# The turn of the fourth weight part ahead of the turn of x of tile 0 in a one-layer RWKV tower

### Which function is being tuned?

```python
h = patchify(x) @ W.T + b            # 36 patches of 768 values each, to 256
h = concat([cls_token, h]) + pos_enc # 37 tokens an image
h = h + mixing(layernorm(h))         # RWKV time mixing: Wk, Wv, Wr, a scan over tokens, Wo
x = layernorm(h)

def fp4_linear(x, w):                # blocks of 16 along the last dim, both operands
    xq, wq = fp4_quant_dequant(x), fp4_quant_dequant(w)
    return einsum('bsk,nk->bsn', xq, wq)

gate = fp4_linear(x, w_gate)         # 704 x 256
y = fp4_linear(x, w_up)              # 704 x 256
h = h + fp4_linear(silu(gate) * y, w_down)   # 256 x 704
```

### What was edited?

PE turns weight part 3 before x of tile 0, where it turned it behind. ScalarE's list, the banks and all semaphores stay.

```diff
             turn_weights(2)
             mix_out(1)
             mix_out(2)
+            turn_weights(3)
             turn_x(0)
-            turn_weights(3)
             gate_up(0, 0)
             gate_up(0, 1)
             gate_up(0, 2)
```

### What did one profiled run look like?

How to read it: one execution, slowest core, us unless ns; L and a number is a source line. 1 busy time by engine, 2 the same in 40 slices (tenths; PEclk the granted TensorE clock), 3 DMA queues, 4 the chain that set the end, 5 groups by cost and what they waited for, 6 DMA issues and landing times.

```text
span 63.1 us, 1047 instructions; the slowest of 8 cores (61.9 to 63.1 us)
## 1 busy us (share of the span) xinstructions
PE 54.3 (86%) x292; PEld 38.6 (61%) x292; DVE 50.3 (80%) x151; ACT 36.7 (58%) x90; POOL 39.5 (63%) x79
## 2 busy tenths in 40 slices
PE   0799949899989995989969799979999999999910
PEld 0799938668866793768765533434467278766800
DVE  0046699985999999999999999999999999894210
ACT  0745935014069989999089886793472956643100
POOL 5602068096699589838989998139989949516000
PEclk9999999999999999999999999999999999999999
DMA  0796999999983000000000000000000000002021
GB/s 0 167 197 171 329 253 260 319 333 366 320 302 145 7 10 5 5 5 0 0 0 0 0 0 0 0 0 0 0 0 0 10 0 0 0 0 72 5 74 42
DMA packets 2277, 5.36 MB, mean 85 GB/s; under 512 B 424, under 2 KB 992, under 8 KB 2144
## 3 DMA queue, kind: packets, MB, share of 16 engines
q1 hardware_dynamic: 2048, 5.26, 28.8%
q10 hardware_dynamic: 224, 0.04, 0.4%
HBM read 5.00 MB, written 0.30 MB: 84 GB/s over the span
## 4 chain that ended last, share of the span: by engine, by line
DVE 44%; PE 16%; ACT 10%; DMA 9%; POOL 8%; issue 7%; SPq 1%; DVEq 0%; ACTq 0%
DMA gu_nat<-in_w_gate_up 9%; DVE bank L686 5%; PE bank L1023 4%; DVE bank L696 4%; ACT q_abs L541 3%; DVE gu_nat L702 3%; PE bank L1044 3%; DVE q_abs L710 3%; DVE mixed L769 3%; DVE hid L702 3%; PE bank L1145 3%; DVE hid L832 3%; PE bank L1149 2%; DVE q_scale L336 2%; ACT xt L490 2%
## 5 line engine op out<-in xcount | busy, mean ns | idle before, releaser
L1088 PE MATMUL bank<-gu_full,x_full 128*111 128x512 f32 (+3 forms) x24 | 10.1, 563 | 0.5 <-ACT x_full L550 0.5
L997 PE MATMUL bank<-ident 128*128 128x128 f32 x42 | 7.2, 348 | 2.0 <-POOL cst L351 2.0
L1023 PE MATMUL bank<-w_t,patch_t 128*111 128x256 f32 (+2 forms) x36 | 8.4, 384 | 0.3 <-DMA patch_t<-in_patches 0.3
L997 PEld LDWEIGHTS bank<-ident 128*128 128x128 f32 x42 | 7.0, 261 | 2.1 <-POOL cst L351 2.0
L1088 PEld LDWEIGHTS bank<-gu_full,x_full 128*111 128x111 f32 (+1 forms) x24 | 4.1, 180 | 5.6 <-issue 4.3
L1044 PE MATMUL bank<-mixed,att_t 128*128 128x111 f32 (+1 forms) x48 | 7.2, 303 | 0.2 <-issue 0.2
L1044 PEld LDWEIGHTS bank<-mixed,att_t 128*128 128x128 f32 x48 | 6.6, 190 | 1.2 <-issue 1.1
L1023 PEld LDWEIGHTS bank<-w_t,patch_t 128*111 128x111 f32 (+2 forms) x36 | 5.8, 166 | 2.4 <-DMA patch_t<-in_patches 0.5
L329 POOL TENSOR_TENSOR gu_nat<-gu_nat,q_scale 128x768 f32<-128x768 f32 (+1 forms) x4 | 5.5, 1384 | 2.0 <-DVE gu_nat L729 1.9
L541 ACT ACTIVATE q_abs<-gu_nat 128x768 bf16<-128x768 f32 (+1 forms) x4 | 3.2, 789 | 5.5 <-DVE gu_nat L702 5.5
L1145 PE MATMUL bank<-dn_t,h_dqt 128*111 128x256 f32 (+3 forms) x24 | 6.1, 383 | 0.0
(11 more groups left out here) (106 smaller groups left out, 126.7 us busy)
## 6 DMA issues: line engine op xcount, KB each, us to landing
gu_nat<-in_w_gate_up SPq DMA_DIRECT2D x3, 384.0 KB, 6.4
att_t<-in_w_mix SPq DMA_DIRECT2D x1, 1024.0 KB, 13.3
w_t<-in_w_embed SPq DMA_DIRECT2D x2, 384.0 KB, 8.6
dn_nat<-in_w_down SPq DMA_DIRECT2D x1, 704.0 KB, 14.4
patch_t<-in_patches SPq DMA_DIRECT2D x1, 363.0 KB, 10.1
patch_t<-in_patches SPq DMA_DIRECT2D x1, 333.0 KB, 8.7
gu_nat<-in_w_gate_up SPq DMA_DIRECT2D x1, 256.0 KB, 3.2
patch_t<-in_patches SPq DMA_DIRECT2D x1, 192.0 KB, 10.5
```

What stands on the lines that cost most here:

```text
L997: nc.tensor.matmul(banks[bank][:, 0:P], ident[:, :], ident[:, :], start=True, stop=True)
L1023: last = nc.tensor.matmul(ps[0:n, 0:C], patch_t[:, at:at + n], w_t[:, c, :], start=False, stop=(c == FC - 1))
L1088: last = nc.tensor.matmul(both(ps[0:n, 0:2 * cn]), x_full[:, j, k, 0:n], both(gu_full[:, k, :])[:, :, c0:c0 + cn], start=(k == 0), stop=(k ...
```

### How fast was the old version?

| | before |
|---|---|
| time, median of 3 runs | 64.99 us (64.87 to 65.08) |
| the profiled execution: its own time, and its span on the slowest core | 64.96 us, 63.1 us |
| spans of the 8 cores | 61.9 to 63.1 us |
| busy in the span: PE, VectorE, ScalarE, GpSimd | 86%, 80%, 58%, 63% |
| the chain that ended last, by engine | VectorE 44%, PE 16%, ScalarE 10%, DMA 9%, GpSimd 8% |

### What was expected?

The prediction took a chain of waits through PE, ScalarE and VectorE, mostly on VectorE to the end, to bound the kernel: 64.99 + 0.65 for ScalarE's delay - 0.05 given back is 65.6 us, range 65.2 to 65.9.

### Did it help?

The kernel now needs 0.7% more time.

The changed kernel takes 65.43 us (65.24 to 65.54, 7 runs) against 64.98 us (64.81 to 65.08, 7 runs) for the kernel before: a ratio of 1.007, 95% interval 1.0043 to 1.0097. It is slower by 0.45 us. The profiled execution took 65.43 us, with a span of 63.5 us on its slowest core.

What follows compares the result with a forecast made beforehand.

Steps and rivals of the forecast that it cites:

- The first half fits into PE's hole, the second does not and starts at 35.88 as before: PE, idle 0.39 before x of tile 0: three transposes fit; the other half waits for ScalarE's copy of part 2, ending 35.82.
- x of tile 0 is turned by about 36.8, its two transposes taking 0.3 to 0.4: PE turns part 3's second half until about 36.44, only then x of tile 0, whose input was ready at 35.12.
- ScalarE copies x in 0.37 and then the weight half, 0.65 to 0.7 later than before: ScalarE stands from 35.82 until about 36.8, copies x until 37.15, then the weight half, which came at 36.46 before.
- VectorE's start on x of tile 1 follows ScalarE, and little is given back, 0.05: Norm (36.95 before) and VectorE's maxima (37.44 before) directly follow ScalarE's delay; VectorE had no sizeable hole ahead, so 0.05 returns.
- The gate-up products, about 0.9 later, are hidden by ScalarE's late use of them: PE's first gate-up product of tile 0 starts about 0.9 later; ScalarE takes its results late enough to hide that.
- The other side, all of part 3 turned inside the hole on the slowest core, 64.6: Early part 2 copies let part 3 fit PE's hole; ScalarE's 0.39 wait goes; 64.6 us. Chance of over 0.3% faster: 0.04.

### Why was the prediction right, and where its sum was off?

The kernel that turns weight part 3 (the last of the gate and up weights, turned in two halves that go to two PSUM banks) ahead of x of tile 0 took 65.43 us against 64.98, within the range of 65.2 to 65.9. The forecast of 65.6 was 0.17 too high.

**The main cause** of the 0.45 us is that the second half of part 3 goes to a PSUM bank that ScalarE has still to empty. PE stands 0.82 us in front of it, with x of tile 0, ready at 35.12, behind it in PE's list; ScalarE's copy of x, the norm of x of tile 1 behind that copy and VectorE's start on it (the maxima of its blocks) then come late, and VectorE's last result is 0.44 later. With that half in a bank that is free, and all else as in the changed kernel, x was turned without a wait, and the time was that of the kernel before measured beside it (65.36 us against 65.39, ratio 0.9997, interval 0.997 to 1.0023). With the bank freed one copy earlier, PE's wait fell by 0.39 us and the last result came 0.40 us earlier.

- *The first half fits into PE's hole, the second does not and starts at 35.88 as before:* right. It started at 35.88. The hole that the change fills was no loss: with only the first half ahead of x the last result was 0.07 us later than before the change.
- *x of tile 0 is turned by about 36.8, its two transposes taking 0.3 to 0.4:* too late. PE's timeline has 0.35 for them, but the first of the two starts at 36.27, while the row of the second half of part 3 (0.55 from 35.88) still runs. ScalarE started its copy at 36.66.
- *ScalarE copies x in 0.37 and then the weight half, 0.65 to 0.7 later than before:* this is the term that was mis-sized; it measured 0.45 (36.91 against 36.46). The copy of x started 0.14 earlier than the forecast's 36.8, and it delays its successor by 0.25 and not by 0.37: it starts at 36.66 and lasts 0.36, but the weight half starts at 36.91. The trace of the kernel before showed it: two copies that together last from 34.96 to 35.82, and the copy of x that starts at 35.70. The Trainium skill, "ScalarE: Activation LUTs", section "What ACT_TABLE_LOAD costs", says that back-to-back activations overlap by about 93 ns; the 0.11 of this trace agrees in kind and is a little more. In sum, ScalarE's wait of 0.39 ahead of the weight half went and one of 0.83 ahead of x came: 0.44.
- *VectorE's start on x of tile 1 follows ScalarE, and little is given back, 0.05:* right on the path, and nothing was given back. The maxima came at 37.88 instead of 37.44, VectorE having stood 0.52 for the norm, and the last result at 60.72 instead of 60.28: 0.44 both times, and 0.45 in the time. From the maxima to the last result there were 22.84 us before and after, and 22.82 to 22.84 in three variants of the changed kernel (the waiting half in another bank, its bank freed earlier, only the first half ahead of x), though their first products started up to 0.49 apart.
- *The gate-up products, about 0.9 later, are hidden by ScalarE's late use of them:* right here; they were 0.81 later, ScalarE took the first of them without a wait, and VectorE waited for none of them. But VectorE was itself 0.44 late by then, so this shows a slack of 0.37 beside it and not of 0.81. The slack is not wide. With the copy of x put behind the next norm, the products were 1.43 later with VectorE on time; it then waited 0.73 for the gated products, the last result came 1.34 later on a core at full clock, and the kernel took 67.83 us against 65.39.
- *The other side, all of part 3 turned inside the hole on the slowest core, 64.6:* it did not happen on any core, since all eight had the second half behind the copy. With the other bank, which makes it happen, the last result was only 0.17 us earlier than before the change. So the price of 0.4 in that rival was too large as well: behind ScalarE's wait stood VectorE's own list. Before the change VectorE's maxima on x of tile 1 started 0.95 after the row ahead of them (37.44 and 36.49); with the other bank they started 0.80 after it, with no idle time between, so 0.15 was all that an earlier norm could win there.

The Trainium skill, "TensorE: Matmul & The Clock Gate", section "Step-by-step: what each phase is for", says that PE keeps its matmuls in program order and pulls only weight loads forward. The traces agree on the matmuls: x's transposes never passed the waiting half.

### What carries over to other kernels?

A hole in an engine that runs its list in order is only worth filling where the hole delays the end, and with work whose every semaphore is already up: look up for each piece its input and the buffer that it writes, and who frees that buffer and when. Here half of the moved work met that, and the other half held up ready work for the next engine; another bank cured it, and still won next to nothing, as the hole had cost nothing. When a delay is summed over a run of instructions, take the distance from start to start and not the lengths of the records.

### What did the runs show of the hardware?

- ScalarE's records overlap: the copy of x lasts 0.36 and its successor starts 0.25 after it; the weight half lasts 0.49 and its successor starts 0.37 after it.
- PE's granted clock fell on some cores in the kernel with x copied late. There PE stood 0.82 us, did five transposes (three of weights, two of x), and stood 1.09 us. On the slowest core the clock then was 0.71 from 38 to 40 and 0.50 from 40 to 42 (the lower of its two levels, 1.2 GHz). On three more cores it was 0.50 to 0.56 in the first of these stretches and 0.59 to 0.81 in the second; on one of them it had begun to fall before 38 (0.84 from 36 to 38). The twelve products took 6.58 to 6.67 us on these four cores. On the other four, with waits of the same length, the clock stayed at 1.00 and they took 4.98, so the waits alone do not decide it. Counted from the same VectorE instruction (L807), the four cores added their last result after 30.6 to 30.7 us, the others after 29.5 to 29.6. In each of the four executions three to five cores had a mean clock of 0.970 to 0.974; of the 25 executions of the kernel before beside them three had one core each at 0.949 to 0.974. With the waits of 0.82 and 0.45 of the changed kernel the products took 4.98 on all cores, at a clock of 1.000 on the slowest.
